# Decoder layer with eight experts: six staging buffers, down matrices loaded among the staged units, padding issued early, and the last but one down product ahead of the last turn

## The chip, the cores and the metric

One NeuronCore of a Trainium2 chip runs the whole layer in one launch. The metric is device time in microseconds. The profile shows one execution of the program, with the busy time of TensorE (PE, and PEld for its weight loads), VectorE (DVE), ScalarE (ACT) and GpSimd (POOL), and the queues of SyncE (SPq) and of the other engines.

## The reference

x is 4 batches of 256 rows by 256 (float32). Three blocks follow each other, each on a layer norm of x and added to it.

```
# 1. memory
gate = sigmoid(n @ Wg + bg); store = (n @ Wv) * gate * c
mem[t] = 0.95 * mem[t-1] + store[t]           # along the 256 rows of a batch
x += (mem * sigmoid(n @ Wq + bq) * c) @ Wo
# 2. attention weights over 256 context rows, added as they are
kv = ctx @ W_k.T + b_k
x += softmax(normalise((n @ kv) @ kv.T / 16) * gamma + beta)
# 3. eight experts, one per row, and one shared
logits = n @ router_w; e = argmax(logits); s = sigmoid(max(logits))
out = (silu(s*n @ gate_w[e]) * (s*n @ up_w[e])) @ down_w[e]
x += out + (silu(n @ sh_gate) * (n @ sh_up)) @ sh_down
```

## The kernel before

**Front.** Each batch of 256 rows passes some twenty steps (`turn1`, `gate`, `value`, `query`, `recall`, `context_mix`, `similarity`, `turn3`, `router`, `rank`, `shared_gate` and so on), each with a part on several engines. The steps of the four batches are interleaved by four lists written out in the program, `PE_ORDER`, `ACT_ORDER`, `DVE_ORDER` and `POOL_ORDER`: each engine runs its list in order and waits on semaphores. `name:n` is a step for batch n, or for weight unit n.

**Weights.** Products are made of float32 split in two: each weight matrix of 256x256 is a unit that SyncE loads into a ring of staging buffers, `stage` (`RING`, four of them). ScalarE copies the upper half out (`weight_hi:n`, line 491), then VectorE (units 0 to 2) or GpSimd (units 3 to 20, `weight_lo:n`, line 441) subtracts it from the staged values. Only then is the buffer free: unit n waits for both halves of unit n - `RING` (`load_unit`, line 306). Units 3 and 4 are the shared gate and up matrices, 5 to 20 those of the experts, two each. The down matrices (`dn`) are loaded as they are.

**Routing.** Per batch, `route` on VectorE takes the maximum, the expert and a one-hot of it; `rank` on TensorE counts rows ahead of each row; `destination` makes the row's place in `x_sorted`, an array in device memory with one region per expert; `scale_rows` and `scatter` on GpSimd write the scaled rows there (line 434). The last `destination` also writes the eight counts (`cnt`, `counts_made`). Then SyncE and ScalarE write a tile of padding behind each region's rows (`pad_regions`, line 289, four each, at addresses read from `cnt`), and SyncE a fixed one behind all regions (line 341). `slot_table` on VectorE computes in some twelve small steps which expert and which first row each of 15 tiles has; its last step writes `tr` (line 801, `table_made`).

**Expert loop.** SyncE waits for the table, for all padding and all scatters, and loads tiles of 128 sorted rows into a ring of four (line 353). TensorE, behind the last `shared_down` and behind `unit_lo` of all units, reads the 15 expert numbers into registers (line 1054). Then it runs for each tile: `rows_turn` (1050), `gate_up` (872), `hidden_turn` (1071) and `down` (1079), in the order of the loop below. ScalarE and VectorE make the operands between, ScalarE the result (line 628), and GpSimd adds each tile's result into the output by an indirect DMA (line 455).

```
for s in range(NS + 1):                    # TensorE, NS = 15
    if s < NS:      hidden_turn(s, ...)
    if s >= 1:      down(s - 1, ...)
    if s + 3 < NS:  rows_turn(s + 3, ...)
    if s + 2 < NS:  gate_up(s + 2, ...)
```

SyncE's queue is, in order: the first loads, units 3 to 20 with the shared down matrix behind unit 4, the eight down matrices, the fixed padding, its four paddings behind `counts_made`, the rows of the first four tiles, the four stores of the base output, the other rows.

Of the kernel before, what the change touches and what calls it, by code (L numbers as in the profile page):

```python
# [26 lines left out]
P = 128  # L27
# [7 lines left out]
    turn1:0 turn_ctx:0 turn_wk:0 turn_ctx:1 gate:0 value:0 query:0 kv:0 kv:1 turn1:1 recall:0 gate:1  # L35
    turn_kv:0 value:1 turn2:0 query:1 context_mix:0 turn1:2 similarity:0 recall:1 turn1:3 gate:2
    turn2:1 value:2 query:2 context_mix:1 gate:3 similarity:1 recall:2 query:3 turn2:2 turn3:0
    value:3 router:0 context_mix:2 similarity:2 router_turn:0 recall:3 shared_gate:0 turn3:1 turn2:3
    shared_up:0 rank:0 context_mix:3 router:1 similarity:3 shared_up:1 router_turn:1 shared_gate:1
    turn3:2 shared_down:0 router:2 shared_gate:2 rank:1 router_turn:2 shared_up:2 rank:2 turn3:3  # L40
    shared_down:1 router:3 router_turn:3 rank:3 shared_down:2 shared_gate:3 shared_up:3
    shared_down:3
# [3 lines left out]
    weight_hi:0 turned1_hi:0 weight_hi:1 turned_wk:0 weight_hi:2 turned_ctx:0 turned_ctx:1  # L46
    gate_tanh:0 norm1:1 query_tanh:0 kv_bias:0 turned1_hi:1 kv_bias:1 weight_hi:3 gate_tanh:1
    turned_kv:0 weight_hi:4 turned2:0 norm1:2 query_tanh:1 mixed:0 turned1_hi:2 norm1:3 weight_hi:5
    weight_hi:6 weight_hi:7 turned1_hi:3 gate_tanh:2 turned2:1 weight_hi:8 softmax_exp:0
    query_tanh:2 weight_hi:9 mixed:1 weight_hi:10 gate_tanh:3 norm3:0 query_tanh:3 turned3_hi:0  # L50
    weight_hi:11 weight_hi:12 turned2:2 softmax_exp:1 mixed:2 weight_hi:13 router_copy:0
    score_tanh:0 norm3:1 weight_hi:14 turned3_hi:1 turned2:3 shared_tanh:0 softmax_exp:2 mixed:3
    weight_hi:15 router_copy:1 weight_hi:16 score_tanh:1 norm3:2 shared_tanh:1 weight_hi:17
    turned3_hi:2 softmax_exp:3 router_copy:2 score_tanh:2 norm3:3 turned3_hi:3 shared_tanh:2
    weight_hi:18 weight_hi:19 router_copy:3 score_tanh:3 shared_tanh:3 weight_hi:20
# [3 lines left out]
    stats1:0 norm1:0 weight_lo:0 turned1_lo:0 weight_lo:1 weight_lo:2 stats1:1 stats1:2 memory:0  # L59
    centre_kv:0 turned1_lo:1 centre_kv:1 residual2:0 stats1:3 memory:1 turned1_lo:2 sim_stats:0  # L60
    residual2:1 sim_scale:0 turned1_lo:3 memory:2 residual3:0 sim_stats:1 residual2:2 sim_scale:1
    turned3_lo:0 memory:3 residual3:1 sim_stats:2 route:0 residual2:3 sim_scale:2 turned3_lo:1
    shared_hidden:0 residual3:2 sim_stats:3 route:1 destination:0 sim_scale:3 turned3_lo:2
    shared_hidden:1 residual3:3 route:2 destination:1 shared_add:0 destination:2 turned3_lo:3
    shared_hidden:2 shared_add:1 route:3 destination:3 slot_table:3 shared_add:2 shared_hidden:3
# [4 lines left out]
    rstd1:0 rstd1:1 rstd1:2 weight_lo:3 sim_eps:0 rstd1:3 weight_lo:4 weight_lo:5 sim_rstd:0  # L70
    weight_lo:6 weight_lo:7 weight_lo:8 sim_eps:1 rstd3:0 sim_rstd:1 weight_lo:9 weight_lo:10
    weight_lo:11 weight_lo:12 sim_eps:2 rstd3:1 sim_rstd:2 weight_lo:13 weight_lo:14 sim_eps:3
    scale_rows:0 rstd3:2 sim_rstd:3 scale_rows:1 weight_lo:15 scatter:0 rstd3:3 scale_rows:2
    scatter:1 scatter:2 scale_rows:3 scatter:3 weight_lo:16 weight_lo:17 weight_lo:18 weight_lo:19
# [10 lines left out]
def decoder_kernel(nc, x, ctx_in, Wv, Wg, bg, Wq, bq, Wo, W_k, b_k, gamma, beta,  # L85
# [3 lines left out]
    E = router_w.shape[1]  # L89
# [5 lines left out]
    REGION = N + P  # L95
# [11 lines left out]
    RING = 4  # L107
# [5 lines left out]
    with ExitStack() as ctx:  # L113
# [150 lines left out]
        def rows(w):  # L264
            return w.rearrange("(k p) n -> p k n", p=P)
# [29 lines left out]
        def _(sp):  # L295
# [31 lines left out]
            load("rw", rw[:, :, :], router_w.rearrange("(k p) e -> p k e", p=P))  # L327
            for n in range(PROJ, len(units)):
                load_unit(n)
                if n == RING:  # L330
                    load("shd", shd[:, :, :], rows(sh_down_w))
            for e in range(E):
                load("dn", dn[:, e], rows(down_w[e]))
# [6 lines left out]
            sp.wait_ge(pad_made, 1)  # L340
            sp.dma_start(x_sorted[E * REGION:E * REGION + P, :], pad[:, :]).then_inc(padded, 16)
# [124 lines left out]
        def _(act):  # L466
# [167 lines left out]
            for s in range(NS + 1):  # L634
                if s + 1 < NS:
                    tile_tanh(s + 1, (s + 1) % 2, s + 1 >= 2)
                if s < NS:
                    hidden_copy(s, s % 2, s >= 2)
                if s >= 1:
                    result(s - 1, (s - 1) % 2, (s - 1) % TILE_RING, (s - 1) // TILE_RING or None)  # L640
                if s + 3 < NS:
                    rows_hi(s + 3, (s + 1) % 2, True)
# [222 lines left out]
        def _(pe):  # L865
# [227 lines left out]
            for s in range(NS + 1):  # L1093
                if s < NS:
                    hidden_turn(s, s % 2, s >= 2)
                if s >= 1:
                    down(s - 1, (s - 1) % 2, e[s - 1], s >= 3)
# [30 lines left out]
```

## Time and profile before

| | us |
|---|---|
| median of three runs (149.34 to 150.68) | 149.98 |
| the profiled execution | 148.53 |
| its span, first to last instruction | 146.8 |
| busy in the span: TensorE, VectorE, GpSimd, ScalarE | 114.6, 90.5, 75.0, 66.1 |
| mean granted clock of TensorE, as a share of 2.4 GHz | 0.934 |

Times in rows of the trace are microseconds from the start of the span. The profiled execution lies a little below the three runs; differences are worked out on the span.

### The profile page before, as it was taken

Reading aid. Unit: us, or ns where it says so; the run is one execution under the profiler, and the core shown is the slowest. Engines: PE = TensorE matmul, PEld = TensorE weight load, DVE = VectorE, ACT = ScalarE, POOL = GpSimd, SP = SyncE. Lnnn points to the kernel's source line nnn. Section 1 sums busy time; section 2 is a strip of 40 time slices with the busy share of each in tenths; the row PEclk is TensorE's granted clock in tenths of the full one; section 3 lists DMA queues with packets and bytes.
Section 4 is the critical chain, followed back from the end, with each engine's and each line's share of the span. In section 5 each row is a group of like instructions: output and inputs, shape, how many; then the busy total and the mean of one; then the engine's idle time right before and its main releaser. Section 6 shows DMA issues by size and latency. Waiting matters only on the chain.

```text
span 146.8 us, 2532 instructions
## 1 busy us (share of the span) xinstructions
PE 114.6 (78%) x679; PEld 94.1 (64%) x679; DVE 90.5 (62%) x279; ACT 66.1 (45%) x169; POOL 75.0 (51%) x110
## 2 busy tenths in 40 slices
PE   0199999999998989987776026189999999999800
PEld 0169688798894877957575024058888888888500
DVE  2666896699699998897769961025554354453200
ACT  3175767968477294733701100024444454553500
POOL 5206046195486594968769910000164654655780
PEclk9999999999999999999999857758999999999975
DMA  3997702226016222040235898493254354234200
GB/s 136 224 292 170 255 6 71 74 74 190 29 47 174 68 71 76 0 150 0 76 115 193 249 286 299 115 324 81 71 99 75 70 106 76 28 37 45 28 1 0
DMA packets 18924, 16.44 MB, mean 112 GB/s; under 512 B 4320, under 2 KB 18656, under 8 KB 18912
## 3 DMA queue, kind: packets, MB, share of 16 engines
q1 hardware_dynamic: 15792, 13.56, 30.9%
q0 software_dynamic: 2544, 2.17, 8.8%
q10 hardware_dynamic: 576, 0.56, 1.1%
q8 instruction: 6, 0.10, 0.3%
q14 instruction: 6, 0.05, 0.1%
HBM read 11.82 MB, written 5.38 MB: 117 GB/s over the span
## 4 chain that ended last, share of the span: by engine, by line
PE 59%; DVE 12%; DMA 8%; SPq 6%; POOL 5%; issue 5%; ACT 2%; POOLq 0%; ACTq 0%
PE bG L872 14%; PE bQ L872 13%; PE bO L1079 4%; PE bV L1079 4%; PE bO L953 4%; DMA ez<-in_ctx_dram 3%; PE bV L872 3%; DMA x_sorted<-pad 3%; SPq L310 3%; PE bS L971 2%; POOL out_dram L455 2%; PE bU L961 2%; PE bT L1050 2%; DMA xs<-x_sorted 1%; POOL x_sorted L434 1%
## 5 line engine op out<-in xcount | busy, mean ns | idle before, releaser
L455 POOL DMA_INDIRECT out_dram<-tq,tid x15 | 23.3, 1552 | 34.9 <-DVE tid L842 32.2
L441 POOL TENSOR_TENSOR gu_lo<-stage,gu_hi 128x512 fp32r<-128x512 f32 x16 | 20.2, 1284 | 4.2 <-ACT gu_hi L491 4.1
L1028 PE MATMUL bV<-shd,xn 128*128 128x256 f32 x32 | 9.2, 438 | 7.5 <-DVE xn L809 7.5
L1028 PEld LDWEIGHTS bV<-shd,xn 128*128 128x128 f32 x32 | 6.8, 224 | 8.7 <-issue 7.7
L491 ACT CAST gu_hi<-stage 128x512 fp32r<-128x512 f32 x16 | 9.5, 618 | 3.5 <-DMA stage<-in_L_ffn_up_w_dram 3.5
L407 POOL TENSOR_SCALAR vareps<-mv 128x2 f32<-128x2 f32 x8 | 1.8, 228 | 16.8 <-DVE mv L662 16.8
L659 DVE BATCH_NORM_STATS2 bn<-res 128x6 f32<-128x256 f32 x24 | 8.9, 413 | 1.9 <-DMA res<-in_x_dram 1.8
L434 POOL DMA_INDIRECT x_sorted<-xs,dest x8 | 8.3, 1035 | 2.9 <-issue 1.9
L472 ACT ACTIVATE xn<-res,shift,rstd 128x256 f32<-128x256 f32 x14 | 7.6, 593 | 3.7 <-POOL shift L415 3.6
L835 DVE SCALAR_TENSOR_TENSOR tg<-tg,bG 128x256 f32<-128x256 f32 x8 | 3.4, 421 | 9.6 <-ACT tg L616 9.6
L411 POOL TENSOR_TENSOR rstd<-vareps,expo 128x2 f32<-128x2 f32 x12 | 8.4, 704 | 0.4
L610 ACT CAST xT_hi<-bT 128x256 fp32r<-128x256 f32 x8 | 2.9, 368 | 12.3 <-PE bT L1050 12.3
L1079 PE MATMUL bV<-dn,xT 128*128 x32 | 8.2, 380 | 0.0
L841 DVE TENSOR_TENSOR xT_lo<-bT,xT_hi 128x256 fp32r<-128x256 f32 x8 | 3.4, 424 | 7.8 <-ACT xT_hi L610 7.8
L878 PE MATMUL bT<-ident,xn 128*128 128x128 f32 x16 | 3.0, 318 | 6.6 <-DVE xn L672 6.6
L953 PE MATMUL bO<-wo,tq 128*128 128x256 f32 x32 | 7.9, 389 | 0.0
L616 ACT ACTIVATE tg<-bG 128x256 f32<-128x256 f32 x8 | 3.1, 383 | 9.9 <-PE bG L872 9.9
L1079 PE MATMUL bO<-dn,xT 128*128 x28 | 7.2, 381 | 0.0
L1050 PE MATMUL bT<-ident,xs 128*128 128x128 f32 x16 | 3.6, 311 | 4.6 <-DMA xs<-x_sorted 4.6
L878 PEld LDWEIGHTS bT<-ident,xn 128*128 128x128 f32 x16 | 2.1, 160 | 7.5 <-issue 7.4
L872 PE MATMUL bG<-gu_hi,xT_hi 128*128 x16 | 6.3, 477 | 0.7 <-DVE xT_lo L841 0.7
L801 DVE SCALAR_TENSOR_TENSOR tr<-te_f,tr_f 1x15 int32<-1x15 f32 x1 | 6.8, 6805 | 0.0
(190 smaller groups left out, 347.3 us busy)
## 6 DMA issues: line engine op xcount, KB each, us to landing
stage<-in_L_ffn_gate_w_dram SPq DMA_DIRECT2D x8, 256.0 KB, 2.7
stage<-in_L_ffn_up_w_dram SPq DMA_DIRECT2D x8, 256.0 KB, 2.7
dn<-in_L_ffn_down_w_dram SPq DMA_DIRECT2D x8, 256.0 KB, 4.8
xs<-x_sorted SPq DMA_DIRECT2D x15, 136.0 KB, 2.1
res<-in_x_dram SPq DMA_DIRECT2D x4, 256.0 KB, 3.7
out_dram<-res SPq DMA_DIRECT2D x4, 256.0 KB, 3.0
x_sorted<-pad SPq DMA_DIRECT2D x5, 136.0 KB, 4.4
x_sorted<-pad ACTq DMA_DIRECT2D x4, 136.0 KB, 2.6
```

Of the source, the lines that this page charges most:

```text
L411: g.tensor_tensor(rstd[:, kind, b, :], vareps[:, kind, b, :], expo[:, :], ALU.pow).then_inc(rstd_made[kind], 1)
L434: g.indirect_dma_start(x_sorted, bass.IndirectOffsetOnAxis(dest[:, t:t + 1], 0), xs[:, t, :], None, bounds_check=E * REGION - 1, oob_is_er ...
L441: g.tensor_tensor(units[n][2], stage[:, n % RING], f32(units[n][1]), ALU.subtract).then_inc(unit_lo, 1)
L455: g.indirect_dma_start(out_rows, bass.IndirectOffsetOnAxis(tid[:, s:s + 1], 0), ry[:, s % TILE_RING, :], None, bounds_check=N - 1, oob_is_ ...
L472: last = a.activation(dst[:, i, :], res[:, b * TB + i, :], ACT.Identity, bias=shift[:, kind, b, i:i + 1], scale=rstd[:, kind, b, i:i + 1])
L491: a.copy(units[n][1], stage[:, n % RING]).then_inc(unit_hi, 1)
L659: v.bn_stats(bn[:, kind, b, i, :], tile(i)).then_inc(bn_raw[kind], 1)
L801: v.scalar_tensor_tensor(tr[:, :], te_f[:, :], float(REGION), tr_f[:, :], ALU.mult, ALU.add).then_inc(table_made, 1)
L872: last = T.matmul(out_ap, l, r, start=(i == 0), stop=(i == len(terms) - 1))
L953: last = T.matmul(psO[:, i, :], tq[:, b % 2, m, i * P:(i + 1) * P], wo[:, m, :], start=(m == 0), stop=(m == KT - 1))
L1028: last = T.matmul(psV[:, i, :], hs[:, b % 2, k, i * P:(i + 1) * P], shd[:, k, :], start=(k == 0), stop=(k == KT - 1))
L1079: last = T.matmul(psY[r][:, 0, :], hT[:, r, k, :], dn[:, e, k, :], start=(k == 0), stop=(k == KT - 1))
```

## The change

`RING` goes from four to six. SyncE issues the fixed padding ahead of unit 3 and a down matrix behind every second unit from unit 6 on. In the expert loop, for the last tile but one, `down` on TensorE moves ahead of the last `hidden_turn`, and `result` on ScalarE ahead of the last `hidden_copy`. All four order lists are new as well; the set of steps in each is the same.

```diff
@@ -32,46 +32,46 @@
 
 
 PE_ORDER = """
-    turn1:0 turn_ctx:0 turn_wk:0 turn_ctx:1 gate:0 value:0 query:0 kv:0 kv:1 turn1:1 recall:0 gate:1
-    turn_kv:0 value:1 turn2:0 query:1 context_mix:0 turn1:2 similarity:0 recall:1 turn1:3 gate:2
-    turn2:1 value:2 query:2 context_mix:1 gate:3 similarity:1 recall:2 query:3 turn2:2 turn3:0
-    value:3 router:0 context_mix:2 similarity:2 router_turn:0 recall:3 shared_gate:0 turn3:1 turn2:3
-    shared_up:0 rank:0 context_mix:3 router:1 similarity:3 shared_up:1 router_turn:1 shared_gate:1
-    turn3:2 shared_down:0 router:2 shared_gate:2 rank:1 router_turn:2 shared_up:2 rank:2 turn3:3
-    shared_down:1 router:3 router_turn:3 rank:3 shared_down:2 shared_gate:3 shared_up:3
-    shared_down:3
+    turn1:0 turn_ctx:0 turn_ctx:1 turn_wk:0 gate:0 value:0 query:0 turn1:1 kv:0 kv:1 recall:0
+    value:1 gate:1 turn2:0 turn_kv:0 query:1 context_mix:0 turn1:2 similarity:0 recall:1 gate:2
+    value:2 turn2:1 query:2 context_mix:1 similarity:1 turn1:3 turn3:0 recall:2 gate:3 value:3
+    turn2:2 query:3 context_mix:2 router:0 similarity:2 router_turn:0 shared_gate:0 recall:3 turn3:1
+    shared_up:0 turn2:3 context_mix:3 router:1 similarity:3 router_turn:1 shared_gate:1 rank:0
+    turn3:2 shared_up:1 router:2 shared_down:0 router_turn:2 rank:1 shared_up:2 turn3:3 rank:2
+    shared_gate:2 router:3 router_turn:3 shared_down:1 rank:3 shared_gate:3 shared_up:3
+    shared_down:2 shared_down:3
 """.split()
 
 ACT_ORDER = """
...
 DVE_ORDER = """
-    stats1:0 norm1:0 weight_lo:0 turned1_lo:0 weight_lo:1 weight_lo:2 stats1:1 stats1:2 memory:0
-    centre_kv:0 turned1_lo:1 centre_kv:1 residual2:0 stats1:3 memory:1 turned1_lo:2 sim_stats:0
-    residual2:1 sim_scale:0 turned1_lo:3 memory:2 residual3:0 sim_stats:1 residual2:2 sim_scale:1
-    turned3_lo:0 memory:3 residual3:1 sim_stats:2 route:0 residual2:3 sim_scale:2 turned3_lo:1
-    shared_hidden:0 residual3:2 sim_stats:3 route:1 destination:0 sim_scale:3 turned3_lo:2
-    shared_hidden:1 residual3:3 route:2 destination:1 shared_add:0 destination:2 turned3_lo:3
-    shared_hidden:2 shared_add:1 route:3 destination:3 slot_table:3 shared_add:2 shared_hidden:3
+    stats1:0 norm1:0 weight_lo:0 weight_lo:1 turned1_lo:0 weight_lo:2 stats1:1 stats1:2 memory:0
+    turned1_lo:1 stats1:3 centre_kv:0 centre_kv:1 residual2:0 memory:1 sim_stats:0 turned1_lo:2
+    sim_scale:0 residual2:1 residual3:0 memory:2 sim_stats:1 turned1_lo:3 turned3_lo:0 sim_scale:1
+    residual2:2 residual3:1 memory:3 sim_stats:2 route:0 sim_scale:2 residual2:3 turned3_lo:1
+    residual3:2 shared_hidden:0 sim_stats:3 route:1 sim_scale:3 destination:0 turned3_lo:2
+    residual3:3 shared_hidden:1 destination:1 route:2 shared_add:0 turned3_lo:3 destination:2
+    route:3 shared_hidden:2 destination:3 shared_add:1 slot_table:3 shared_add:2 shared_hidden:3
     shared_add:3
 """.split()
 
 POOL_ORDER = """
-    rstd1:0 rstd1:1 rstd1:2 weight_lo:3 sim_eps:0 rstd1:3 weight_lo:4 weight_lo:5 sim_rstd:0
-    weight_lo:6 weight_lo:7 weight_lo:8 sim_eps:1 rstd3:0 sim_rstd:1 weight_lo:9 weight_lo:10
-    weight_lo:11 weight_lo:12 sim_eps:2 rstd3:1 sim_rstd:2 weight_lo:13 weight_lo:14 sim_eps:3
-    scale_rows:0 rstd3:2 sim_rstd:3 scale_rows:1 weight_lo:15 scatter:0 rstd3:3 scale_rows:2
-    scatter:1 scatter:2 scale_rows:3 scatter:3 weight_lo:16 weight_lo:17 weight_lo:18 weight_lo:19
+    rstd1:0 rstd1:1 rstd1:2 rstd1:3 weight_lo:3 weight_lo:4 sim_eps:0 weight_lo:5 weight_lo:6
+    sim_rstd:0 weight_lo:7 weight_lo:8 rstd3:0 sim_eps:1 weight_lo:9 sim_rstd:1 weight_lo:10
+    weight_lo:11 weight_lo:12 rstd3:1 sim_eps:2 sim_rstd:2 weight_lo:13 weight_lo:14 scale_rows:0
+    sim_eps:3 rstd3:2 sim_rstd:3 scale_rows:1 scatter:0 rstd3:3 scatter:1 scale_rows:2 scatter:2
+    scale_rows:3 scatter:3 weight_lo:15 weight_lo:16 weight_lo:17 weight_lo:18 weight_lo:19
     weight_lo:20
 """.split()
 
@@ -104,7 +104,7 @@
     REST = PEEL + 2 * LOOPS
     TILE_RING = 2 * KT
     ROUNDS = (NS - 3 - PEEL) // TILE_RING
-    RING = 4
+    RING = 6
     PROJ = 3
 
     x_sorted = nc.dram_tensor("x_sorted", (E * REGION + P, W), F32, kind="Internal").ap()
@@ -325,11 +325,15 @@
             load("gamma", gam[:, :], gamma.unsqueeze(0).to_broadcast([P, S]))
             load("beta", bet[:, :], beta.unsqueeze(0).to_broadcast([P, S]))
             load("rw", rw[:, :, :], router_w.rearrange("(k p) e -> p k e", p=P))
+            sp.wait_ge(pad_made, 1)
+            sp.dma_start(x_sorted[E * REGION:E * REGION + P, :], pad[:, :]).then_inc(padded, 16)
             for n in range(PROJ, len(units)):
                 load_unit(n)
-                if n == RING:
+                if n == PROJ + 1:
                     load("shd", shd[:, :, :], rows(sh_down_w))
-            for e in range(E):
+                if n >= RING and (n - RING) // 2 < E and (n - RING) % 2 == 0:
+                    load("dn", dn[:, (n - RING) // 2], rows(down_w[(n - RING) // 2]))
+            for e in range((len(units) - RING + 1) // 2, E):
                 load("dn", dn[:, e], rows(down_w[e]))
 
             def store_base(b):
@@ -337,8 +341,6 @@
                 sp.dma_start(out_rows[b * S:(b + 1) * S, :].rearrange("(t p) d -> p t d", p=P),
                              res[:, b * TB:(b + 1) * TB, :]).then_inc(base_out, 16)
 
-            sp.wait_ge(pad_made, 1)
-            sp.dma_start(x_sorted[E * REGION:E * REGION + P, :], pad[:, :]).then_inc(padded, 16)
             sp.wait_ge(counts_made, 1)
             pad_regions(sp, mybir.EngineType.SP, 0, E // 2)
 
@@ -634,9 +636,11 @@
             for s in range(NS + 1):
                 if s + 1 < NS:
                     tile_tanh(s + 1, (s + 1) % 2, s + 1 >= 2)
+                if s == NS - 1:
+                    result(s - 1, (s - 1) % 2, (s - 1) % TILE_RING, (s - 1) // TILE_RING)
                 if s < NS:
                     hidden_copy(s, s % 2, s >= 2)
-                if s >= 1:
+                if s >= 1 and s != NS - 1:
                     result(s - 1, (s - 1) % 2, (s - 1) % TILE_RING, (s - 1) // TILE_RING or None)
                 if s + 3 < NS:
                     rows_hi(s + 3, (s + 1) % 2, True)
@@ -1091,9 +1095,11 @@
             gate_up(1, 1, e[1], False)
             pe.wait_ge(sm["base_made"], B)
             for s in range(NS + 1):
+                if s == NS - 1:
+                    down(s - 1, (s - 1) % 2, e[s - 1], True)
                 if s < NS:
                     hidden_turn(s, s % 2, s >= 2)
-                if s >= 1:
+                if s >= 1 and s != NS - 1:
                     down(s - 1, (s - 1) % 2, e[s - 1], s >= 3)
                 if s + 3 < NS:
                     rows_turn(s + 3, (s + 1) % 2, (s + 3) % TILE_RING, (s + 3) // TILE_RING + 1, True)
```

## Rows read from the trace of the kernel before

**Rows 1.** Busy time by stretch: length, each engine's busy us (instructions), granted clock, DMA share, GB/s.

```profile
40.00:50.00 10.00, 9.28 (x61) 7.51 (x60) 9.50 (x34) 6.26 (x16) 7.05 (x9) 1.00 0.37 105
50.00:60.00 10.00, 9.56 (x71) 7.87 (x69) 8.91 (x34) 6.56 (x17) 7.13 (x16) 1.00 0.17 55
60.00:70.00 10.00, 8.37 (x66) 7.16 (x65) 8.66 (x35) 4.99 (x13) 7.72 (x14) 1.00 0.16 55
70.00:75.00 5.00, 3.27 (x33) 2.49 (x33) 3.62 (x11) 2.47 (x6) 3.97 (x7) 1.00 0.29 108
...
79.44:95.00 15.56, 3.41 (x9) 2.53 (x9) 8.10 (x5) 0.62 (x1) 5.50 (x5) 0.73 0.74 228
```

**Rows 2.** The chain of waits, whole span: start us, us, what held it.

```profile
80.15 0.37 SPq L307
...
85.37 0.51 SPq L285
...
88.12 4.37 DMA x_sorted<-pad
92.67 2.19 DMA xs<-x_sorted
...
94.99 0.67 PE bT L1050 x2
...
96.76 2.92 PE bG L872 x6
...
128.96 1.39 PE bG L872 x6
```

**Rows 3.** Timeline of SyncE's queue: start us, us, line, what is issued.

```profile
80.57 4.24 SPq L310 DMA_DIRECT2D dn<-in_L_ffn_down_w_dram  x8
```

**Rows 4.** Timeline of GpSimd, its run of subtractions behind the last scatter.

```profile
78.79 6.15 POOL L441 TENSOR_TENSOR gu_lo<-stage,gu_hi 128x512 fp32r<-128x512 f32 x5
```

**Rows 5.** Timeline of VectorE from 59 us; in brackets the idle time ahead.

```profile
59.05 0.17 DVE L752 TENSOR_REDUCE mx<-bM 128x2 f32<-128x16 f32 x1 [0.84 <-PE bM L984]
...
62.91 0.68 DVE L806 SCALAR_TENSOR_TENSOR xn<-xn,bG 128x512 f32<-128x512 f32 x1
...
74.78 0.15 DVE L769 CAST cnt<-bT 1x8 int32<-1x8 f32 x1 [0.83 <-PE bT L1005]
...
77.69 0.16 DVE L798 TENSOR_TENSOR tr_f<-tile_s,before 1x15 f32<-1x15 f32 x1
...
78.17 6.80 DVE L801 SCALAR_TENSOR_TENSOR tr<-te_f,tr_f 1x15 int32<-1x15 f32 x1
84.90 0.67 DVE L814 SCALAR_TENSOR_TENSOR res<-bV,res 128x512 f32<-128x512 f32 x1
```

**Rows 6.** Timeline of TensorE, the fourth `shared_down`.

```profile
86.99 3.40 PE L1028 MATMUL bV<-shd,xn 128*128 128x256 f32 x8 [7.55 <-DVE xn L809]
```

**Rows 7.** Busy time by stretches of 2 us, as in rows 1, around the hole.

```profile
88.00:90.00 2.00, 2.00 (x6) 1.62 (x5) 0.00 (x0) 0.00 (x0) 0.00 (x0) 0.53 1.08 378
90.00:92.00 2.00, 0.38 (x2) 0.00 (x0) 0.69 (x1) 0.00 (x0) 0.00 (x0) 1.00 0.53 185
92.00:94.00 2.00, 0.00 (x0) 0.00 (x0) 0.00 (x0) 0.00 (x0) 0.00 (x0) 0.83 0.13 25
...
98.00:100.00 2.00, 2.00 (x7) 1.51 (x7) 0.00 (x0) 0.28 (x1) 0.00 (x0) 0.50 0.73 234
```

**Rows 8.** Timeline of GpSimd and ScalarE, the last adds and a result.

```profile
137.84 1.55 POOL L455 DMA_INDIRECT out_dram<-tq,tid  x1 [0.92 <-ACT tq L628]
...
138.25 0.38 ACT L628 ACTIVATE tq<-bO 128x256 f32<-128x256 f32 x1 [0.52 <-PE bO L1079]
...
141.55 1.55 POOL L455 DMA_INDIRECT out_dram<-tq,tid  x1 [0.30 <-issue]
```

**Rows 9.** One line each: duration ns min/median/max, first and last start us.

```profile
L745 DVE SCALAR_TENSOR_TENSOR res<-ez,rsum,res x8: 479/484/485, 36.5 to 64.8; 128x256 f32<-128x256 f32 x8
...
L1054 PEldq TENSOR_LOAD <-te x1: 3382/3382/3382, 87.0 to 87.0; - x1
```

More of the change, by code:

```diff
@@ L43 @@
+    shared_up:0 turn2:3 context_mix:3 router:1 similarity:3 router_turn:1 shared_gate:1 rank:0
+    turn3:2 shared_up:1 router:2 shared_down:0 router_turn:2 rank:1 shared_up:2 turn3:3 rank:2
+    shared_gate:2 router:3 router_turn:3 shared_down:1 rank:3 shared_gate:3 shared_up:3
+    shared_down:2 shared_down:3
 """.split()
 ACT_ORDER = """
-    weight_hi:0 turned1_hi:0 weight_hi:1 turned_wk:0 weight_hi:2 turned_ctx:0 turned_ctx:1
-    gate_tanh:0 norm1:1 query_tanh:0 kv_bias:0 turned1_hi:1 kv_bias:1 weight_hi:3 gate_tanh:1
@@ L48 @@
[L48 to L53, printed above, removed]
@@ L54 @@
-    turned3_hi:2 softmax_exp:3 router_copy:2 score_tanh:2 norm3:3 turned3_hi:3 shared_tanh:2
-    weight_hi:18 weight_hi:19 router_copy:3 score_tanh:3 shared_tanh:3 weight_hi:20
+    weight_hi:0 weight_hi:1 turned1_hi:0 weight_hi:2 turned_wk:0 gate_tanh:0 norm1:1 turned_ctx:0
+    turned_ctx:1 query_tanh:0 turned1_hi:1 kv_bias:0 kv_bias:1 weight_hi:3 weight_hi:4 weight_hi:5
+    weight_hi:6 norm1:2 gate_tanh:1 turned2:0 turned_kv:0 query_tanh:1 mixed:0 weight_hi:7
+    turned1_hi:2 norm1:3 weight_hi:8 weight_hi:9 softmax_exp:0 gate_tanh:2 turned2:1 weight_hi:10
@@ new lines @@
+    mixed:1 query_tanh:2 norm3:0 turned1_hi:3 turned3_hi:0 weight_hi:11 weight_hi:12 weight_hi:13
+    weight_hi:14 softmax_exp:1 gate_tanh:3 turned2:2 query_tanh:3 mixed:2 router_copy:0 norm3:1
+    turned3_hi:1 softmax_exp:2 turned2:3 score_tanh:0 shared_tanh:0 weight_hi:15 mixed:3
+    router_copy:1 weight_hi:16 norm3:2 shared_tanh:1 score_tanh:1 turned3_hi:2 weight_hi:17
+    softmax_exp:3 router_copy:2 weight_hi:18 norm3:3 turned3_hi:3 score_tanh:2 router_copy:3
+    shared_tanh:2 score_tanh:3 weight_hi:19 weight_hi:20 shared_tanh:3
```

## The prediction

> **What bounds the kernel now.** I read the busy table by stretches first. TensorE works nearly without a gap until about 50 us, loses 0.72, 0.44, 1.63 and 1.73 us in the four stretches from 40 to 75 us (4.5 us together), and then does almost nothing between 79.44 and 95.00: 3.41 us of work in 15.56, at a mean granted clock of 0.73 [rows 1]. From 95 us on the expert loop is TensorE back to back. So the price of the kernel that can be had is that hole of 15 us, and the reader should ask which wait ends last there.
>
> The chain of waits answers it: SyncE's queue [rows 2]. The last staged unit is issued at 80.15 and not before, because its staging buffer (one of four) is released by the subtraction `weight_lo:16`, the first of the five that GpSimd runs from 78.79 on, behind its last scatter [rows 4]. Behind that load stand eight down matrices, 4.24 us of issue [rows 3], the fixed padding and SyncE's four count-dependent paddings. The last one is issued at 88.12 and lands 4.37 us later; only then are the rows read (92.67, 2.19 us), and the first expert turn on TensorE starts at 94.99 [rows 2].
>
> Two more things lie in the hole, both hidden today. The timeline of VectorE shows `tr`, the last instruction of the slot table, 1x15 elements, taking 6.80 us from 78.17, where an instruction of the same size a little earlier took 0.16 [rows 5]. It ends at 84.97; GpSimd's run of five subtractions ends at 78.79 + 6.15 = 84.94 [rows 4]. `tr` reads two operands from SBUF, GpSimd's subtraction too: VectorE stood still until GpSimd was through with the whole run. And the fourth `shared_down`, which needs `shared_hidden:3`, queued on VectorE behind `tr`, runs from 86.99 to 90.39, 3.40 us at half clock [rows 6, 7].
>
> A rule of the Trainium skill says what this is: in "SBUF — State Buffer", section "Who interferes with whom", a VectorE instruction with two SBUF inputs contends with a GpSimd instruction that reads SBUF, an exclusive lock held for the whole instruction. The trace agrees on who blocks whom, but here the wait lasted through five GpSimd instructions, not the one in flight. That rule speaks against this change, which puts six of them there.
>
> **The change, part by part.** *SyncE's queue.* With six buffers unit 20 waits for `weight_lo:14`, which GpSimd's new order has ahead of `scale_rows:0`, well ahead of the routing; the down matrices are spread among the units and the fixed padding goes out early. Everything that stood between 80.15 and 85.3 on SyncE is gone from there. SyncE waits at `counts_made` and issues its four paddings at once; from its read of the counts (85.37) to the last of the four issues (88.12) it took 2.75 [rows 2], so they are out some 3 us after the counts and landed 4.4 later, by about 81. The eight early matrices and the padding (2.2 MB) share the DMA engines with staged units that are needed later than they land; I cost them at nothing, and at up to 0.5 us for the padding in front of the first shared units, which ScalarE has 1 us of room for. So padding leaves the path. What is late next?
>
> *The slot table.* The new order of GpSimd ends `scale_rows:3 scatter:3` and then `weight_lo:15` to `20`, six in a row, all with their upper halves ready. VectorE's puts `shared_add:1` ahead of the table. Before, `tr` started 0.62 us ahead of the recorded start of GpSimd's run and was caught; `shared_add:1` (0.67, as the `shared_add` behind `tr`) moves it to about the run's start. It is caught again, by six: 6 x 1.23 = 7.38 us.
>
> *When that run starts.* All of TensorE's steps ahead of `rank:3` are the same set in both orders, so the front can gain no more than the 4.5 us of gaps [rows 1]. It can be walked at two places. Before, VectorE waited 0.84 us for `router_turn:1` (59.05), which stood behind a `shared_up` on TensorE; the new order has it right behind `similarity:3`. And `shared_hidden:1` (from 62.91, two products of 0.7 us, 1.4) ran ahead of `residual3:3`, which starts the last batch's way to the router; the new order swaps them [rows 5]. That is 2.25 us. The end of the way loses some: `rank:3` now stands behind `shared_down:1`, and `destination:3` behind `shared_hidden:2`, while `route:3` is freed of that step and of `shared_add:1`, which had covered the router's latency anyway; counting the same durations, 0.4 us later. Net 1.85: the counts, written at 74.78 to 74.93 [rows 5], come at 73.08. Bounds: a gain of 4.5 (no gap left) and a loss of 2 (a subtraction of 1.23 us ahead of a root on the chain, once or twice); the walk lies in the middle.
>
> *The sum to the first expert turn.* Counts 73.08; from counts to GpSimd's run 3.86 as before (74.93 to 78.79) [rows 4, 5]: 76.94. Six subtractions: 84.32. `tr` ends 0.03 later: 84.35. Then `shared_add:2` and the two products of `shared_hidden:3`, 2.02 us (84.97 to 86.99) [rows 5, 6]: 86.37. The fourth `shared_down` 3.40 us: TensorE will have idled some 8 us, and the same product after 7.55 us of idling ran at 0.50 to 0.53 [rows 6, 7]: 89.77. TensorE's load of fifteen slot numbers took 3.38 us beside that same product [rows 9], so it stays hidden; 0.15 for the branch to the turn: 89.92. SyncE's path is shorter: table 84.35, a load of registers and an issue, 1.0, and 2.19 to land [rows 2] is 87.5. So the turn starts at 89.92, not 94.99: 5.07 us.
>
> *The clock.* In the loop, the first gate and up product took 2.92 us and a later one 1.39 [rows 2]: it ran at 0.50, since TensorE had idled for 4.6 us, from 90.39 to 94.99 [rows 2, 6, 7]. After the change the turn follows `shared_down` at once. The clock came back before that product ended (90:92 was all at 1.00) and held for over 2 us of idling after it (0.83 over 92:94) [rows 7]; here the idle time is below one. So the first product runs at 2.4 GHz: 1.53 us more. From below: nothing gained, if the clock doesn't come back.
>
> *The tail.* `down(13)` ahead of `hidden_turn(14)` makes `result(13)` about 0.9 us earlier. But GpSimd's adds of the last tiles start at 137.84 and 141.55 with one between, 1.85 us apart, 1.55 each and 0.30 of issue; the result of tile 13 was there at 138.63 and waited for the add ahead of it [rows 8]. So the last add doesn't move. `hidden_turn(14)` comes some 0.4 later and `down(14)`, one product nearer, about where it was; it would have 1 us to spare. Nothing, gain or loss; at the outside 0.3 either way.
>
> Sum: 5.07 + 1.53 = 6.6 us off the span of 146.8, 140.2. The profiled execution took 148.53, 1.73 more than its span, so 141.9 in its terms; the median of the runs shown is 149.98, 1.45 above it. Taken from the median: **143.4 us**.
>
> **The rivals.** *(a) `tr` slips through.* If GpSimd's `scatter:3` is held up by 0.6 us or more beyond its place (by `scale_rows:3` behind two scatters), or if VectorE gets its turn behind the first subtraction, the table is ready by about 78, `shared_down` is done by 81, rows are in by 83, and TensorE waits only for the last of the six subtractions, 84.32. The turn is then 10.6 us earlier, with about half of the clock's 1.5: 138.6. Against it: `tr` was caught with 0.62 us in hand and was let in at none of four seams [rows 4, 5]. By the Trainium skill's rule (the same section of "SBUF — State Buffer"), read as a lock for one instruction, this is the case that should come; the row speaks against that reading.
>
> *(b) The front gains nothing.* `tr` is caught, but the counts come at 74.93 or up to 2 us later: 145.3 to 147.3.
>
> *(c) Slower.* `residual3` adds two SBUF operands too (`ez` and `res`). Its eight instructions took 479 to 485 ns each: none met a subtraction [rows 9]. In the new order subtractions come in runs of two, three and two (7 and 8, 10 to 12, 13 and 14) near `residual3:0`, `:1` and `:2`; a caught add costs up to the run, 2.5, 3.7 and 2.5 us, 8.7 in all, on VectorE's path to the router. By my walk the second run ends only 0.3 us before its add. One catch gives 145 to 147; it takes more than 8 us of catches to be over 1% slower: 151.6 or so.
>
> *(d) It doesn't do what it says.* If SyncE still came late (a unit whose buffer is freed late), the turn would stay near 95: 149 to 150. Against it: unit 20's buffer is freed some 20 us earlier by order.
>
> **How the numbers follow.** Forecast 0.56, (a) 0.18, (b) 0.14, (c) 0.09, of which slower 0.04, (d) 0.03. The forecast's own range, with 1 to 2 us of the front and the clock's 1.5 open, is 141 to 146. The 8 in 10 range takes in most of (a) and of (b): 138 to 147. About 1% (1.5 us) is what a measurement of this kernel can tell from no change. Faster by more: forecast, (a), nearly all of (b), half of (c): 0.89; within it: 0.07; slower: 0.04.
>
> **What would show it.** In the new trace: SyncE idle before its paddings, waiting for counts; those issued within 4 us of the counts; `tr` again far over its 0.16 us and ending with GpSimd's sixth subtraction; the fourth `shared_down` at half clock and the turn right behind it; the first product at 1.4 us; the last three adds still 1.85 us apart. Wrong would make me: `tr` of 0.16 us, a `residual3` over 1 us, or counts later than 75.

## The result and the profile after

| | before | after |
|---|---|---|
| median of ten runs each, us | 149.33 (148.36 to 150.68) | 144.14 (143.27 to 146.85) |
| the profiled execution, and its span | 148.53, 146.8 | 143.77, 142.0 |
| start of the first expert turn | 94.99 | 91.72 |
| mean granted clock of TensorE | 0.934 | 0.948 |

After by before is 0.9636, 95% interval 0.959 to 0.9681: 3.6% faster; three of the ten runs after were slow ones (146.19 to 146.85), and the ratio leaves them out. The span lost 4.8 us where 6.6 had been forecast. Lines of the code have moved by two to four (subtractions 443, scatters 436, table 804 and 805, `shared_down` 1032, turn 1054).

Begin where [rows 2, 3] had the trouble, SyncE's queue after the change (start us, us, line, what is issued):

```profile
52.13 0.37 SPq L307 DMA_DIRECT2D stage<-in_L_ffn_up_w_dram  x1
52.55 0.46 SPq L310 DMA_DIRECT2D dn<-in_L_ffn_down_w_dram  x1
74.95 3.07 SPq L289 DMA_DIRECT2D x_sorted<-pad  x4
86.76 1.95 SPq L355 DMA_DIRECT2D xs<-x_sorted  x4
```

The last staged unit goes out 28 us earlier, and the four paddings right behind the counts. But the rows are not read until 86.76: SyncE now waits for the table. VectorE says why (the same columns):

```profile
63.67 0.30 DVE L666 BATCH_NORM_AGGREGATE mv<-bn 128x2 f32<-128x6 f32 x2
...
74.09 0.15 DVE L773 CAST cnt<-bT 1x8 int32<-1x8 f32 x1
...
78.13 7.95 DVE L804 TENSOR_SCALAR te<-te_f 1x15 int32<-1x15 f32 x1
86.01 0.15 DVE L805 SCALAR_TENSOR_TENSOR tr<-te_f,tr_f 1x15 int32<-1x15 f32 x1
```

Fifteen elements in 7.95 us. It is the last step but one, `te`, not `tr` as in [rows 5], and it ends at 86.08. Beside it GpSimd:

```profile
62.47 1.35 POOL L436 DMA_INDIRECT x_sorted<-xs,dest  x1 [1.56 <-DVE dest L780]
64.12 0.98 POOL L436 DMA_INDIRECT x_sorted<-xs,dest  x1 [0.30 <-issue]
65.18 0.24 POOL L409 TENSOR_SCALAR vareps<-mv 128x2 f32<-128x2 f32 x1
...
74.56 0.93 POOL L428 TENSOR_SCALAR xs<-xn,score 128x256 f32<-128x256 f32 x2
76.34 1.06 POOL L436 DMA_INDIRECT x_sorted<-xs,dest  x1 [0.85 <-issue]
77.70 0.97 POOL L436 DMA_INDIRECT x_sorted<-xs,dest  x1 [0.30 <-issue]
78.68 7.38 POOL L443 TENSOR_TENSOR gu_lo<-stage,gu_hi 128x512 fp32r<-128x512 f32 x6
```

Six subtractions, 7.38 us, ending at 86.06; `te` ends 0.02 later. They begin at 78.68, only 0.11 before those of [rows 4], although the counts end 0.69 earlier (74.24 against 74.93): the last scatter stands behind `scale_rows`, and that behind the scatters ahead. From `scatter:0` at 62.47 on, no row of GpSimd's names a wait for another engine, only its own order (`issue`). TensorE then has to wait for the fourth `shared_down` as before:

```profile
88.18 3.75 PE L1032 MATMUL bV<-shd,xn 128*128 128x256 f32 x8 [9.10 <-DVE xn L813]
91.72 0.63 PE L1054 MATMUL bT<-ident,xs 128*128 128x128 f32 x2
...
93.47 0.73 PE L876 MATMUL bG<-gu_hi,xT_hi 128*128 x2 [0.69 <-DVE xT_lo L845]
94.05 0.63 PE L876 MATMUL bG<-gu_hi,xT_lo 128*128 x2
94.51 0.63 PE L876 MATMUL bG<-gu_lo,xT_hi 128*128 x2
94.97 0.38 PE L1054 MATMUL bT<-ident,xs 128*128 128x128 f32 x2
```

The first gate product runs from 93.47 to 94.97, 1.50 us where [rows 2] had 2.92. The stretches of 2 us (columns as in [rows 7]; the granted clock is the third number from the end) show it rising before that product begins (half speed up to 93.47 would give a mean of 0.63 over 92 to 94, and it is 0.72):

```profile
88.00:90.00 2.00, 1.82 (x4) 1.51 (x5) 0.08 (x1) 0.00 (x0) 0.00 (x0) 0.50 0.85 246
90.00:92.00 2.00, 2.00 (x7) 1.52 (x6) 0.03 (x1) 0.00 (x0) 0.00 (x0) 0.50 1.02 348
92.00:94.00 2.00, 1.31 (x6) 0.90 (x5) 1.57 (x5) 0.75 (x2) 0.00 (x0) 0.72 0.37 127
94.00:96.00 2.00, 2.00 (x11) 1.60 (x10) 0.41 (x1) 0.65 (x2) 0.00 (x0) 1.00 0.55 150
```

So 3.27 us of the turn and 1.42 of the clock make 4.7 of the 4.8. The tail, GpSimd's last adds, is 1.85 us from one to the next as in [rows 8]:

```profile
133.07 1.55 POOL L457 DMA_INDIRECT out_dram<-tq,tid  x1 [0.91 <-ACT tq L630]
134.93 1.55 POOL L457 DMA_INDIRECT out_dram<-tq,tid  x1 [0.30 <-issue]
136.78 1.55 POOL L457 DMA_INDIRECT out_dram<-tq,tid  x1 [0.30 <-issue]
```

### The profile page after: what moved, and what is told of

The parts are those of the page before. It is cut to its first block, busy times and chain, and to the rows that moved or that the text cites. A ratio compares the mean times of both kernels' runs of the same rounds, so it can differ in the third digit from the quotient of the medians.

```text
span 142.0 us, 2530 instructions
## 1 busy us (share of the span) xinstructions
PE 113.2 (80%) x679; PEld 93.0 (65%) x679; DVE 91.3 (64%) x279; ACT 65.7 (46%) x169; POOL 75.5 (53%) x110
## 4 chain that ended last, share of the span: by engine, by line
PE 66%; issue 11%; DVE 10%; POOL 5%; ACT 3%; DMA 2%; POOLq 0%; ACTq 0%
PE bG L876 15%; PE bQ L876 12%; PE bO L957 5%; PE bV L1083 4%; PE bV L876 4%; PE bO L1083 4%; PE bU L965 3%; PE bV L1032 3%; PE bS L975 2%; DMA res<-in_x_dram 2%; POOL x_sorted L436 2%; PE bM L876 2%; POOL rstd L413 2%; PE bT L882 1%; PE bT L1054 1%
## 5 line engine op out<-in xcount | busy, mean ns | idle before, releaser
L804 DVE TENSOR_SCALAR te<-te_f 1x15 int32<-1x15 f32 x1 | 8.0, 7953 | 0.0
L957 PEld LDWEIGHTS bO<-wo,tq 128*128 128x128 f32 x32 | 5.8, 190 | 1.3 <-issue 0.7
L839 DVE SCALAR_TENSOR_TENSOR tg<-tg,bQ 128x256 f32<-128x256 f32 x7 | 2.9, 421 | 5.5 <-ACT tg L618 5.5
L876 PE MATMUL bG<-gu_hi,xT_hi 128*128 x16 | 5.8, 444 | 0.7 <-DVE xT_lo L845 0.7
## 6 DMA issues: line engine op xcount, KB each, us to landing
xs<-x_sorted SPq DMA_DIRECT2D x15, 136.0 KB, 2.1
x_sorted<-pad SPq DMA_DIRECT2D x5, 136.0 KB, 3.3
x_sorted<-pad ACTq DMA_DIRECT2D x4, 136.0 KB, 3.2
```

The source lines that it names most:

```text
L804: v.tensor_scalar(te[:, :], te_f[:, :], E - 1.0, None, ALU.min)
L876: last = T.matmul(out_ap, l, r, start=(i == 0), stop=(i == len(terms) - 1))
L957: last = T.matmul(psO[:, i, :], tq[:, b % 2, m, i * P:(i + 1) * P], wo[:, m, :], start=(m == 0), stop=(m == KT - 1))
```

## The experiments

Each kernel was timed in three rounds against the kernel before. `e1` to `e4` share seven runs of it (median 149.17), `e5` to `e8` another seven (148.53). "The first product" is the gate product of the first tile. The same front takes a different time in each profiled execution: the last batch's statistics start at 63.24 to 64.92 in the five kernels whose orders are those of after (after itself and `e2` to `e5`). So times of two traces are not compared to better than a microsecond or two; distances within a trace are, which repeat to 0.03.

**SyncE's part alone** (`e1`). The kernel before with its four buffers, lists and tail; only SyncE's queue is changed.

```diff
+            sp.wait_ge(pad_made, 1)
+            sp.dma_start(x_sorted[E * REGION:E * REGION + P, :], pad[:, :]).then_inc(padded, 16)
             for n in range(PROJ, len(units)):
                 load_unit(n)
...
-            for e in range(E):
-                load("dn", dn[:, e], rows(down_w[e]))
+                if n >= RING and (n - RING) // 2 < E and (n - RING) % 2 == 0:
+                    load("dn", dn[:, (n - RING) // 2], rows(down_w[(n - RING) // 2]))
```

> The kernel before with SyncE's part of the change alone: down matrices among the staged units, fixed padding early; four staging buffers, the old order lists, the old tail. My theory (what held the expert loop was what stood in SyncE's queue behind the last unit; ring and lists add little): the last unit still goes out at about 80.2, the four paddings at 81 to 84, landed by 88; table at 85.0 and fourth shared_down 87.0 to 90.4 as before; rows issued at 88.5 and landed at 90.7, so the first turn at about 90.8 instead of 95.0 and the first product at full clock, 1.4 us: span 141 to 141.5, ratio 0.96 to 0.965, as much as the whole change. Rival (the ring of six or the lists carry the gain): first turn at 93 or later, span 145 to 147, ratio 0.985 to 1.0.

Measured: 142.39 us, 0.9543 [0.9468, 0.9618], span 141.2. Its queue, with the last unit as late as in [rows 2]:

```profile
80.69 0.37 SPq L307 DMA_DIRECT2D stage<-in_L_ffn_up_w_dram  x1
81.80 2.44 SPq L289 DMA_DIRECT2D x_sorted<-pad  x4
86.12 1.94 SPq L353 DMA_DIRECT2D xs<-x_sorted  x4
```

Unit 20 still waits for `weight_lo:16`, but nothing stands between it and the paddings. That is enough: the table is caught (`tr`, 6.82 us), `shared_down` runs from 87.55, the turn starts at 91.09, and the rows come in time for it. The rows were issued 2.4 us earlier than I had expected, and the ratio lies below my range. The whole gain of the change is in this part, and more: its four runs (141.60 to 142.96) all lie below the four of `e4` (143.28 to 144.25), the changed kernel with the old tail, timed against the same seven; the intervals of the two ratios overlap a little. So buffers and lists on top of it made the kernel some 1.4 us slower. The traces show where: from the start of the counts to the turn it is 15.77 us here and 17.63 in after, since the run behind the counts has six subtractions instead of five (7.38 against 6.16) and follows them 0.58 later (4.44 against 3.86), and earlier counts did not make up for both.

**Buffers, lists and tail without it** (`e5`). The changed kernel with SyncE's queue in the order of before.

```diff
-                if n >= RING and (n - RING) // 2 < E and (n - RING) % 2 == 0:
-                    load("dn", dn[:, (n - RING) // 2], rows(down_w[(n - RING) // 2]))
-            for e in range((len(units) - RING + 1) // 2, E):
+            for e in range(E):
                 load("dn", dn[:, e], rows(down_w[e]))
...
+            sp.wait_ge(pad_made, 1)
+            sp.dma_start(x_sorted[E * REGION:E * REGION + P, :], pad[:, :]).then_inc(padded, 16)
             sp.wait_ge(counts_made, 1)
```

> The changed kernel with SyncE's queue as before (all down matrices behind the last unit, then the fixed padding): the ring of six, the new lists and the tail alone. Theory (what counts is that nothing stands in SyncE's queue at the counts, and the ring and the lists do that too, since they free unit 20's buffer at 52): down matrices out by 57, padding too, SyncE idle until the counts, everything behind as in the changed kernel: first turn 91.7, span 142.0 within 0.7, ratio 0.957 to 0.97. Rival (the spreading is needed): first turn at 95, ratio over 0.98.

Measured: 144.18, 0.9715 [0.962, 0.981], span 141.9; the ratio is just above my range, and its interval takes in the whole change's 0.9636. SyncE's queue:

```profile
52.45 4.17 SPq L310 DMA_DIRECT2D dn<-in_L_ffn_down_w_dram  x8
74.89 2.97 SPq L289 DMA_DIRECT2D x_sorted<-pad  x4
```

The eight matrices are issued at once, to 56.62, and wait for nobody; `te` takes 7.91 us, and the turn is at 91.64. The two parts are two ways to the same end: each clears SyncE's path, after which the caught table sets the turn. SyncE's part on top of buffers and lists adds nothing (144.14 against 144.18).

**The old tail** (`e4`). The changed kernel with `down` and `result` in the old order.

```diff
-                if s == NS - 1:
-                    down(s - 1, (s - 1) % 2, e[s - 1], True)
                 if s < NS:
                     hidden_turn(s, s % 2, s >= 2)
-                if s >= 1 and s != NS - 1:
+                if s >= 1:
```

> The changed kernel without the edit of the tail: down of the last tile but one behind the last hidden_turn, its result behind the last hidden_copy, as before. Theory (GpSimd's adds, 1.85 us apart, set the end): the last three adds start 1.85 us apart as with the edit, span 142.0 within 0.3, ratio 0.96 to 0.968. Rival (the edit is worth what result(13) gains): the adds start 0.5 to 0.9 us later behind the last product, span 142.5 to 142.9, ratio 0.967 to 0.971.

Measured: 143.78, 0.9642 [0.9577, 0.9708], against 0.9636 with the new tail. The last adds start at 133.56, 135.41 and 137.26, 1.85 apart, all 0.49 later than in after. That is the rival's number, but the turn is 0.50 later too (92.22), so the delay comes from ahead of the loop and not from the tail. No worth of the tail edit is seen.

**The root ahead of the scatter** (`e6`). Tests why GpSimd's run came no earlier: `rstd3:3`, the root on the last batch's way to the router, had its statistics at 63.97 and started at 65.18, behind `scatter:0`. Here it goes first.

```diff
-    sim_eps:3 rstd3:2 sim_rstd:3 scale_rows:1 scatter:0 rstd3:3 scatter:1 scale_rows:2 scatter:2
+    sim_eps:3 rstd3:2 sim_rstd:3 scale_rows:1 rstd3:3 scatter:0 scatter:1 scale_rows:2 scatter:2
```

> The changed kernel with rstd3:3 ahead of scatter:0 in GpSimd's list instead of behind it. Theory (the front lost 1.2 us because that root waited from 63.97 to 65.18 for the scatter; but GpSimd's own chain of scatters, not the counts, sets when its last run starts): counts about 1 us earlier, 73.2 instead of 74.24; the scatters each 1 us later, the run of six from about 79.7 instead of 78.7; the table, now 2.5 us ahead of the run, is no longer caught (steps of 0.16 us, ready at 77.2), and the first turn comes behind the run, 87.2. Span 138 to 140, ratio 0.935 to 0.95: faster by an edit that makes GpSimd later. Rival (the run follows the counts): run from 77.6, a step of the table caught again, first turn 90.7, span 141, ratio 0.955.

Measured: 142.13, 0.9585 [0.9524, 0.9647], span 140.2. GpSimd, then VectorE:

```profile
64.52 0.23 POOL L409 TENSOR_SCALAR vareps<-mv 128x2 f32<-128x2 f32 x1 [3.15 <-DVE mv L666]
...
66.87 1.25 POOL L436 DMA_INDIRECT x_sorted<-xs,dest  x1 [0.80 <-DVE dest L780]
...
79.87 0.97 POOL L436 DMA_INDIRECT x_sorted<-xs,dest  x1 [0.30 <-issue]
```

```profile
77.73 0.16 DVE L804 TENSOR_SCALAR te<-te_f 1x15 int32<-1x15 f32 x1
77.82 0.15 DVE L805 SCALAR_TENSOR_TENSOR tr<-te_f,tr_f 1x15 int32<-1x15 f32 x1
```

From the start of the statistics to that of the counts it is 9.50 us (64.13 to 73.63), in after 10.42. From the counts to the run it is 7.08 (73.78 to 80.86), in after 4.44. The first shows what the scatter in front of the root cost, 0.9; the second that the run follows GpSimd's own chain of scatters and `scale_rows`, which began later here, and not the counts. It came 1.2 later than I expected, and the ratio is above my range. Still, a later run made the kernel faster: from the counts to the turn it is 14.70 us, in after 17.63, and its four runs (141.77 to 142.44) lie below the four of `e5` (143.44 to 145.86), timed against the same seven; the intervals of the ratios overlap a little. `te` now starts 3.1 us ahead of the run and slips through. TensorE waits 5.60 us for the last subtraction instead and turns at 88.33.

**The run made to wait for the table** (`e2`). A wait of GpSimd on `table_made` stands in the code ahead of subtraction number `LAST_AFTER_TABLE`; 26 means never.

```diff
-        LAST_AFTER_TABLE = 26
+        LAST_AFTER_TABLE = 15
```

> The changed kernel, with GpSimd waiting for the slot table ahead of weight_lo:15 instead of nowhere (one constant, 26 to 15). Theory that GpSimd's run of subtractions shuts VectorE out: the last two steps of the table take 0.16 us each, the table is there at 78.4, GpSimd's run starts at about 78.8 and ends at 86.2, the fourth shared_down runs at 80.5 to 82.5 at full clock, and the first turn waits only for the run: 86.3 to 86.5 instead of 91.7. Span 136.5 to 138 (the clock may fall in the 4 us before), ratio 0.925 to 0.935. Rival (those steps are slow of themselves, by their integer output or the like): the step still takes 7 to 8 us, the run starts behind it, first turn at 94 or later, span over 144.

Measured: 139.91, 0.9368 [0.928, 0.9455], span 138.1. `te` and `tr` take 0.16 and 0.15, ready at 77.97; the run starts at 78.23 and ends at 85.68, so the wait delays GpSimd by nothing. From the start of the counts to the turn it is 12.07 us (73.67 to 85.74), in after 17.63; from the counts to the last add, 59.24 against 62.69. So 5.56 us were won ahead of the turn and 2.1 of them lost behind it. TensorE and its clock tell where:

```profile
80.81 2.64 PE L1032 MATMUL bV<-shd,xn 128*128 128x256 f32 x8 [2.15 <-DVE xn L813]
85.74 0.69 PE L1054 MATMUL bT<-ident,xs 128*128 128x128 f32 x2 [2.29 <-POOL gu_lo L443]
...
87.54 1.21 PE L876 MATMUL bG<-gu_hi,xT_hi 128*128 x2 [0.69 <-DVE xT_lo L845]
...
90.26 0.63 PE L1054 MATMUL bT<-ident,xs 128*128 128x128 f32 x2
90.54 1.20 PE L876 MATMUL bQ<-gu_hi,xT_hi 128*128 x2
```

```profile
82.00:84.00 2.00, 1.45 (x4) 0.64 (x2) 0.51 (x1) 0.00 (x0) 2.00 (x2) 0.50 0.67 174
...
90.00:92.00 2.00, 2.00 (x8) 1.51 (x7) 1.05 (x3) 0.76 (x2) 0.00 (x0) 0.50 0.05 16
```

The gate product takes 2.72 us (87.54 to 90.26) instead of 1.50, the up product behind it 2.24 (to 92.78) instead of 1.50. The clock fell during `shared_down` (2.64 us) and stayed at 1.2 GHz until about 92.

**The operand moved out of SBUF** (`e3`). Tells the place of the operand from a mere matter of time: no wait is added, `te_f` lies in PSUM.

```diff
-        te_f = sb("te_f", [1, NS])
+        te_f = bT[0:1, 128:128 + NS]
```

> The changed kernel, with the row te_f of the slot table kept in PSUM, so that the last two steps have no SBUF input and one SBUF input; GpSimd's order as it is. Theory of a shared SBUF port: both steps take about 0.2 us although GpSimd's run starts beside them, table at 78.4, first turn at 86.2, span 136.5 to 138, ratio 0.925 to 0.935. Rival (any VectorE instruction is held while GpSimd runs, or these are slow of themselves): one of them again takes 7 to 8 us, span 142, ratio 0.96.

Measured: 140.27, 0.941 [0.9347, 0.9473], span 139.0. VectorE and GpSimd:

```profile
79.40 0.16 DVE L804 TENSOR_SCALAR te<-bT 1x15 int32<-1x15 f32 x1
79.49 0.15 DVE L805 SCALAR_TENSOR_TENSOR tr<-bT,tr_f 1x15 int32<-1x15 f32 x1
```

```profile
79.94 7.41 POOL L443 TENSOR_TENSOR gu_lo<-stage,gu_hi 128x512 fp32r<-128x512 f32 x6
```

`te` starts 0.54 us ahead of the run, as in after (0.55), `tr` 0.45 ahead; neither is held. So it was the place of the operand. `tr` still reads `tr_f` from SBUF here: one operand in SBUF is not by itself what gets a step caught. `shared_down` runs at full clock (1.97 us), the turn waits for the last subtraction (87.41), and the first product is slow again, 2.72 us; the span is 1.0 above my range.

**SyncE's part and the wait** (`e7`). The kernel of `e1` with `LAST_AFTER_TABLE = 16`, its first subtraction behind the scatter.

> The kernel before with SyncE's part of the change (four buffers, old lists, old tail) and GpSimd's wait for the table ahead of weight_lo:16. Theory (the expert loop waits for the last of: GpSimd's run; SyncE's rows): table at 78.4, run of five from 78.8 or 79.3 to about 85.2, rows issued at 86.1 as with the queue alone (its paddings go out at 81.8 behind the last unit) and landed at 88.3, so the first turn at 88.4 and not at the run's end: span 138.5 to 139.5 with the clock down again for the first product, ratio 0.93 to 0.945. Rival (the ring of six would be needed for any gain from the wait): as the queue alone, 141.2, ratio 0.954.

Measured: 142.03, 0.9526 [0.9432, 0.9621], span 140.4. With the catch gone, `shared_down` is done by 83.4 and four buffers do cost something: unit 20 goes out at 80.53, paddings at 81.64, rows at 85.91, and TensorE waits 4.86 us for rows until 88.26. In `e2` rows were not what ended last. So the buffers and lists are worth something once the table is free, 0.9368 against 0.9526 (the intervals overlap a little); from the counts to the turn it is 12.07 us in `e2` and 13.10 here. The first product was slow (2.72), which I had not counted in full.

**A shorter run** (`e8`). The changed kernel with two of the six subtractions moved ahead of the routing, and the wait. ScalarE's list, where `weight_hi:15` and `16` move ahead too, is not shown.

```diff
-        LAST_AFTER_TABLE = 26
+        LAST_AFTER_TABLE = 17
...
-    weight_lo:11 weight_lo:12 rstd3:1 sim_eps:2 sim_rstd:2 weight_lo:13 weight_lo:14 scale_rows:0
+    weight_lo:11 weight_lo:12 rstd3:1 sim_eps:2 weight_lo:13 sim_rstd:2 weight_lo:14 weight_lo:15
+    weight_lo:16 scale_rows:0
...
-    scale_rows:3 scatter:3 weight_lo:15 weight_lo:16 weight_lo:17 weight_lo:18 weight_lo:19
+    scale_rows:3 scatter:3 weight_lo:17 weight_lo:18 weight_lo:19
```

> The changed kernel with GpSimd's wait for the table, and the run behind it cut from six subtractions to four: weight_lo:13 to 16 moved into gaps of GpSimd at 46.5 and 52 us, weight_hi:15 and 16 on ScalarE behind norm3:1. Theory: table at 78, run 78.3 to 83.3, rows issued at 81.4 and landed at 83.7, first turn at 83.8 with the fourth shared_down just over and the clock still up: span 133.5 to 135, ratio 0.905 to 0.92. Rival (a moved subtraction meets an add of residual3, or holds up a root): the front 1 to 3 us later, span 135.5 to 138.

Measured: 137.38, 0.9258 [0.9203, 0.9314], span 136.0, the fastest here. The run of four ends at 83.87; now the rows come last:

```profile
81.41 1.97 PE L1033 MATMUL bV<-shd,xn 128*128 128x256 f32 x8 [2.15 <-DVE xn L814]
84.45 0.41 PE L1055 MATMUL bT<-ident,xs 128*128 128x128 f32 x2 [1.07 <-DMA xs<-x_sorted]
...
85.97 0.99 PE L877 MATMUL bG<-gu_hi,xT_hi 128*128 x2 [0.60 <-DVE xT_lo L846]
...
88.47 0.63 PE L1055 MATMUL bT<-ident,xs 128*128 128x128 f32 x2
```

```profile
84.00:86.00 2.00, 0.88 (x5) 0.43 (x5) 0.78 (x4) 0.74 (x2) 0.00 (x0) 1.00 0.91 274
86.00:88.00 2.00, 2.00 (x5) 1.65 (x6) 0.30 (x2) 0.00 (x0) 0.00 (x0) 0.56 1.01 347
```

The turn came 0.65 us after the expected 83.8; the clock did not hold. The span lies in the rival's range, but not by the rival's cause: from the statistics to the counts it is 10.44 us, as in after, and no `residual3` took over 486 ns. TensorE waited only 1.07 us ahead of the turn, and the first product still took 2.50 at 0.56.

## Why the prediction came out as it did

The direction held, and so did what happens behind GpSimd's run; the gain in the span was 1.8 us too large, and one step failed. That 144.14 came within 0.74 of the forecast 143.4 is partly luck: the median before was 149.33 over ten runs and not 149.98, and the profiled execution of before lay 0.80 below its median, that of after 0.37. Together this is 1.1 us the other way.

**The step that failed: "Net 1.85".** I took 1.85 us off the counts and let GpSimd's run follow them at the old distance: counts 73.08, run 76.94. The counts ended at 74.24 and the run began at 78.68; in the five kernels with this front it began at 78.23 to 79.94, never near 76.94. Up to the last batch's statistics the gain came in size: they started at 65.88, 66.41 and 66.27 in the three kernels with the old front, and in those five at 63.24 to 64.92, 2.3 earlier in the mean (2.25 walked). That the two walked places made it is not shown one by one: the wait ahead of `route:1` is gone, but waits of 0.50 and 0.20 us stand near it in after (57.05 and 59.10). What was lost came behind that point, on GpSimd's queue, which I had left out. The distances show it, free of the drift between executions (from the start of the statistics to the start of the counts, and from the end of the counts to the start of the run):

| us | before, `e1`, `e7` | after, `e2` to `e5` | `e6` |
|---|---|---|---|
| statistics to counts | 8.89 to 8.91 | 10.42 to 10.44 | 9.50 |
| counts to the run | 3.86 to 3.87 | 4.41 to 4.44 | 7.08 |

The first grew by 1.52 (0.4 forecast), 0.9 of it because `residual3:3` came so early that `rstd3:3` met `scatter:0`, as `e6` shows by undoing it. The second grew by 0.58 (nothing forecast), because GpSimd no longer waits for VectorE there. In before it did, for the statistics and for the last places; GpSimd's row of `rstd3:3` there and that of the first half of `scatter:3`:

```profile
66.28 0.24 POOL L407 TENSOR_SCALAR vareps<-mv 128x2 f32<-128x2 f32 x1 [1.19 <-DVE mv L662]
...
76.44 1.04 POOL L434 DMA_INDIRECT x_sorted<-xs,dest  x1 [1.03 <-DVE dest L776]
```

In after the one starts 1.21 us behind its statistics (63.97 to 65.18), and the other follows `scale_rows:3` with no wait. In the terms of the prediction's sum this accounts for the miss: the turn was at 91.72 against 89.92, 1.80 late, of which the counts are 1.16, the longer distance 0.58, and the steps behind the run 0.06. But what set the run was GpSimd's own chain, 16.21 us from the start of `scatter:0` to the run, which the prediction did not add up; earlier counts alone would not have mended that. In `e6` the counts were 0.9 nearer to the statistics, and the run came later with its chain.

**What held.** SyncE's path went away, and its paddings were out by 78.02, within 4 us of the counts; `e1` and `e5` show that either of the two parts does it. The table was caught for exactly six subtractions, 7.38 us. From the end of the run to `shared_down` 2.12 (2.05 forecast), from there to the turn 3.54 (3.55); the record of `shared_down` itself is 3.75, at half clock all through, but the turn overlaps its end. The first product gained 1.42 (1.53 forecast), though the clock came back later than I had it, between 92 and 94, not before `shared_down` ended. The tail gave nothing that `e4` could show.

**A detail that was wrong.** It was `te` that was caught, not `tr`; I had taken two operands from SBUF as the condition. `te` reads one. The Trainium skill ("SBUF — State Buffer", section "Who interferes with whom") also counts `tensor_scalar` among the operations that, under conditions on their operands, can take the port pair shared with GpSimd, and says that whoever issues first has it for its whole instruction. `e3` agrees on the place, since the same step from PSUM took 0.16 us. On the length the measurement decides: VectorE got in at none of five seams.

**The rivals.** (a) named the right condition, a later run: in `e6` the table got through by it, and `e2` and `e3` freed it by other edits. How much later is enough lies between two rows: `te` 0.55 us ahead of the run was caught in after, a `te` 0.71 ahead took 0.16 in `e1`. Its 138.6 was 1.3 us short of `e2`'s 139.91, in spans 2.65 short: the turn came at 85.74 and not at 84.39, and from there to the end it took 52.36 us where (a) had 51.06, because I had set the clock at half of 1.5 us and the first two products took 2.72 and 2.24 us, in before 2.92 and 1.64. (b) was largely true: the counts gained 0.69 us, but the run's start, from which the sum goes on, only 0.11. By (b)'s sum with a front that gains nothing the span is 142.05; it was 142.0. (c) did not come: the eight `residual3` took 479 to 486 ns, though one began 0.16 us before the recorded end of a run of three. (d) is excluded by SyncE's rows.

**Still open** is what the clock asks for. With a caught table TensorE idles for 9 us in after, runs `shared_down` at 1.2 GHz and meets the first product at 2.4. With a free one the first product was slow, 2.50 to 2.72 us instead of 1.50, in all of `e2`, `e3`, `e6`, `e7` and `e8`. That is part of why all five came out above the spans I expected of them; I have no experiment that holds the clock through that stretch.

## What to carry to other kernels

When a new order moves a step earlier, walk every queue on its way, GpSimd's too: a step that comes early may meet an instruction that it used to follow at a distance, and a distance between two steps can be reused only if the same wait still ends last. Look at tiny VectorE instructions with absurd durations beside a GpSimd run: one wait that starts the run behind them, or an operand in PSUM, gave 3 to 4 us here with six buffers, and almost nothing with four, where the next wait stood close behind (`e7` against `e1`). When several edits each clear the same path, try them singly: one of them may be the whole gain, and here the others, added to it, cost some 1.4 us.

## What the runs showed of the hardware

VectorE is held from before GpSimd's run is recorded to begin. In `e1` `te` started 0.71 us ahead and took 0.16, `tr` started 0.62 ahead and took 6.82:

```profile
78.62 0.16 DVE L800 TENSOR_SCALAR te<-te_f 1x15 int32<-1x15 f32 x1
78.71 6.82 DVE L801 SCALAR_TENSOR_TENSOR tr<-te_f,tr_f 1x15 int32<-1x15 f32 x1
```

In after `te` was caught at 0.55, in `e4` and `e5` at 0.50. The distance by itself does not decide: in `e2`, where GpSimd had to wait for the table, `te` and `tr` started 0.49 and 0.41 us ahead of the run and took 0.16 and 0.15. Once caught it stays so through five or six subtractions in a row.

TensorE's clock fell to 0.50 in stretches where the engine had idled far less than the 7.5 us of the kernel before: in `e2` during a product that followed 2.15 us of waiting, in `e8` at 86 after waits of 2.15, 1.07 and 0.60 us with work between. The idle time alone does not tell: `e2`, `e3`, `e6` and `e8` waited 2.14 or 2.15 us ahead of the fourth `shared_down`, which took 2.64 us in `e2` and 1.96 to 1.97 in the other three.
